# Position products over 128 rows instead of 96 in a two-layer attention kernel

**Trace summary.** One profiled execution on the slowest core, in us unless ns is written; L12 is line 12 of the kernel. 1 busy time (PEld: TensorE's weight loads), 2 busy tenths in 40 slices (PEclk: granted clock), 3 DMA queues, 4 the chain that ended last, 5 costly groups with the idle time before them and its releaser, 6 DMA issues.

```text
span 348.2 us, 4355 instructions; the slowest of 8 cores (339.1 to 348.2 us)
## 1 busy us (share of the span) xinstructions
PE 316.3 (91%) x1627; PEld 172.0 (49%) x1627; DVE 217.5 (62%) x299; ACT 239.0 (69%) x285; POOL 42.1 (12%) x46
## 2 busy tenths in 40 slices
PE   2799997999999999999799998599999999999980
PEld 1478985444443333334578897333333444333440
DVE  2859634428496949693954963541949494966470
ACT  1257544899699999996134854379999999999520
POOL 6624103040320000000002510300000000000000
PEclk9998555999999999999957955599999999999985
DMA  6207885597495979300000698565878788820021
GB/s 186 51 0 112 185 134 94 186 169 121 73 114 94 115 97 113 45 2 0 1 3 0 96 183 150 91 190 83 112 102 107 104 105 112 104 40 0 2 68 30
DMA packets 14268, 31.11 MB, mean 89 GB/s; under 512 B 3320, under 2 KB 5176, under 8 KB 14240
## 3 DMA queue, kind: packets, MB, share of 16 engines
q1 hardware_dynamic: 12416, 24.68, 48.0%
q0 software_dynamic: 1712, 6.01, 5.5%
q10 hardware_dynamic: 112, 0.07, 0.1%
HBM read 7.94 MB, written 6.03 MB: 40 GB/s over the span
## 4 chain that ended last, share of the span: by engine, by line
PE 79%; DMA 7%; DVE 6%; SPq 2%; ACT 2%; issue 2%; ACTq 0%
PE scores L591 32%; PE acc L602 27%; PE scores L537 6%; DMA q<-split 5%; PE scores L579 4%; PE scores L503 3%; DMA qk_bias<-in_L_qk_bias 2%; DVE inverses L898 2%; PE acc L579 2%; DVE late L908 2%; PE acc L547 2%; PE scores L618 1%; SPq L416 1%; ACT probs_ring L763 1%; DVE sums L896 1%
## 5 line engine op out<-in xcount | busy, mean ns | idle before, releaser
L763 ACT ACTIVATE probs_ring<-scores 128x1024 f32<-128x1024 f32 x192 | 185.9, 1022 | 33.8 <-PE scores L591 33.8
L591 PE MATMUL scores<-q,k 128*128 128x512 f32 x384 | 117.5, 430 | 7.8 <-DMA q<-split 7.8
L591 PEld LDWEIGHTS scores<-q,k 128*128 128x128 f32 x384 | 66.8, 193 | 95.0 <-issue 41.6
L602 PE MATMUL acc<-probs_ring,v 128*32 128x512 f32 x768 | 103.3, 610 | 1.2 <-ACT probs_ring L763 1.2
L881 DVE CAST q<-q 112x2048 fp32r<-112x2048 f32 x36 | 42.7, 1242 | 25.2 <-DMA q<-split 16.0
L898 DVE RECIPROCAL inverses<-sums 128x512 f32<-128x512 f32 (+1 forms) x14 | 40.6, 2897 | 0.5
L908 DVE TENSOR_TENSOR late<-acc,inverses 32x512 f32<-32x512 f32 (+3 forms) x56 | 34.2, 611 | 1.8
L896 DVE LOAD_MASK_SELECT sums<-acc x28 | 0.3, 9 | 55.6 <-PE acc L602 55.6
L602 PEld LDWEIGHTS acc<-probs_ring,v 128*32 128x32 f32 x768 | 15.2, 108 | 37.9 <-issue 32.4
L485 POOL CAST q_parts<-q_parts 32x1024 fp32r<-32x1024 f32 x12 | 12.4, 1034 | 101.1 <-ACT q_parts L725 100.2
L579 PE MATMUL scores<-q_parts,tables 96*128 96x192 f32 x96 | 20.7, 387 | 1.6 <-issue 1.6
(11 more groups left out here) (85 smaller groups left out, 203.6 us busy)
## 6 DMA issues: line engine op xcount, KB each, us to landing
q<-split SPq DMA_DIRECT2D x24, 256.0 KB, 5.7
scratch_h<-q POOLq DMA_DIRECT2D x8, 640.0 KB, 7.1
q<-scratch_h SPq DMA_DIRECT2D x80, 64.0 KB
k<-late SPq DMA_DIRECT2D x36, 128.0 KB, 8.0
q<-q_parts SPq DMA_DIRECT2D x12, 256.0 KB, 7.1
q<-q_parts SPq DMA_DIRECT2D x12, 128.0 KB, 7.4
q<-q SPq DMA_DIRECT2D x16, 64.0 KB
x<-in_x SPq DMA_DIRECT2D x4, 192.0 KB, 4.6
```

Source lines behind the costliest of these rows:

```text
L591: last = nc.tensor.matmul(dst[:, half(n)], t.k[p % 2][:, e, bass.ts(KEY_TILES[s], 128)], t.q[p % 2][:, KEY_TILES[s] % VARIANTS, e, half(n) ...
L602: last = nc.tensor.matmul(t.acc[p % 2][VW * m:VW * (m + 1), :], t.v[:, p, KEY_TILES[s], HD * e:HD * e + VW], probs[:, e, half(n)], start=( ...
L763: nc.scalar.activation(t.probs[n % P_RING][:, e, :], score_buffer(t, m)[:], ACT.Exp, bias=-SHIFT).then_inc(S.exp_done, 1)
```

**Starting point.**

- time, median of 3 runs: 349.47 us (348.68 to 349.62)
- the profiled execution: 349.95 us, its span 348.2 us
- spans of the 8 cores: 339.1 to 348.2 us
- granted TensorE clock, mean of a core: 0.885 to 0.917
- busy share of the span: PE 91%, PEld 49%, ACT 69%, DVE 62%, POOL 12%
- chain of waits that ended last: PE 79%, DMA 7%, DVE 6%, SPq 2%, ACT 2%

**Reference program.**

```python
x = x + L0(_gn(x), ...)
x = x + L1(_gn(x), ...)          # as L0, with low-rank adapters on q, k and v

# one layer
attn = einsum('bqc,bkc->bqk', q * SCALE, k)
rel_h = einsum('bhwc,hkc->bhwk', r_q, Rh)      # Rh[h, k] = rel_pos_h[h - k + 31]
rel_w = einsum('bhwc,wkc->bhwk', r_q, Rw)
attn = softmax(attn + rel_h[..., :, None] + rel_w[..., None, :])
out = attn @ v @ proj_w + proj_b
```

**Change tried.**

`q_parts` and `tables` get 32 more rows, which are set to zero once, and the position products contract over all 128. `tables` is cleared whole, as before; the new rows of `q_parts` get a clearing of their own on GpSimd, for which TensorE waits. Nothing else writes these rows.

```diff
@@ class SharedSemaphores
+        self.padded = sem("padded")
@@ class Tiles
-        self.tables = sb("tables", [QROWS, 1 + 2 * TABLE], F32R)
+        self.tables = sb("tables", [128, 1 + 2 * TABLE], F32R)
...
-        self.q_parts = sb("q_parts", [QROWS, PAIRS, N], F32R)
+        self.q_parts = sb("q_parts", [128, PAIRS, N], F32R)
@@ set_tables
-    own = t.tables[:, 1:].rearrange("p (n b) -> p n b", b=2)[:, :, 0]
+    own = t.tables[0:QROWS, 1:].rearrange("p (n b) -> p n b", b=2)[:, :, 0]
@@ tensor_layer
     pe.wait_ge(W.table_set, 1)
+    pe.wait_ge(G.padded, 1)
     pe.wait_ge(S.qk_lo, Q_SPLITS)
@@ fast_program, GpSimd
         nc.gpsimd.memset(t.v[:, :, :, HD:HD + 1], 1.0).then_inc(G.ones_set, 1)
+        pool.wait_ge(G.ones_set, 1)
+        nc.gpsimd.memset(t.q_parts[QROWS:128].bitcast(F32), 0.0).then_inc(G.padded, 1)
+        pool.wait_ge(G.padded, 1)
         pool.wait_ge(G.onehot_loaded, 16)
```

**Predicted.** The prediction took TensorE to limit each layer in the stretch where the change acts. From 349.5 us it took 5.9 us for faster position products and added 1 us for the clearing: 344.6 us, predicted as 345.0 us, range 341.0 to 351.0 us.

**Outcome.** Run time went up by 1.3%.

The change makes the kernel slower. It takes 353.7 us (352.51 to 353.81, 4 runs) against 349.48 us before; the ratio is 1.0128, 95% interval 1.0093 to 1.0163. That is 4.2 us more, where 4.5 us less was forecast. In three of the executions after, the profiled one among them, one die was over 1% behind the other, and the ratio goes by the other two, 353.66 and 353.81 us; a fifth execution took 352.47 us.

What follows compares the result with a forecast made beforehand.

Steps and rivals of the forecast that it cites:

- zero rows hold the clock up: Position products: zero rows count as work of the array, so 128 rows keep the clock from falling from 1.00 to 0.50.
- a product saves 60 ns, 5.9 us in all: Position products: 154 ns each against 214 ns, about 55 in the first layer and 44 in the second, 3.3 and 2.6 us.
- the value products behind them get quicker but hide behind the copy: Value products after the position products: also quicker, but hidden behind the 9.16 us copy that lands last; no saving counted.
- all of it reaches the scores: From position products to scores: the whole 5.9 us saved in two layers was taken off the kernel's time.
- the clearing costs about 1 us at the start: Start: clearing on GpSimd, about 5.4 us, moves the k casts from 7.0 to 10.5 us, meeting small VectorE operations: about 1 us.
- The rival: Position products: the clock ignores rows, products stay at 214 ns, the start's collision remains, 350.5 us; no separate chance given.

**Why the prediction was wrong.**

The prediction was 345.0 us, from the 349.5 us of before; the kernel took 353.7 us, a ratio of 1.0128 (1.0093 to 1.0163).

**The main cause is what the change adds around the products, not the products.** With the clearing on GpSimd and TensorE's new wait, but the products still over 96 rows, the kernel took 353.25 us. It has two parts of like size, each measured alone: the clearing 1.6 us, the wait 2.0 us, each against 349.6 us for the kernel before in the same series. The ratios multiply to 1.0105, and both together measured 1.0111.

| kernel | time, us | ratio to before (95%) |
|---|---|---|
| clearing on GpSimd, no new TensorE wait, 96 rows | 351.21 | 1.0046 (1.0026 to 1.0066) |
| one new TensorE wait, nothing else | 351.6 | 1.0059 (1.0036 to 1.0082) |
| both, 96 rows | 353.25 | 1.0111 (1.0069 to 1.0152) |
| the change: both, 128 rows | 353.7 | 1.0128 (1.0093 to 1.0163) |
| clearing on VectorE, wait, 96 rows | 351.26 | 1.0056 (1.0035 to 1.0077) |
| clearing on VectorE, wait, 128 rows | 351.55 | 1.0076 (1.0049 to 1.0103) |

**That zero rows hold the clock up: right.** The clock was at 1.00 in most of the position products with 128 rows. With the same clearing and waits and 96 rows it fell to 0.50 in every core and stayed there.

**That a product saves 60 ns, 5.9 us in all: wrong, the mis-sized term.** The 154 ns for a product at the higher clock came from a count of 13 in a window of 2 us. Such a count takes in products that were running as the window opened: the products last 0.34 to 0.41 us and overlap. Counted in the same way at 0.50 there are 11 in 2 us, 182 ns; the forecast set a count for one clock beside a chain for the other. The chain of waits has it right, 16 products in 2.95 us, 184 ns, against 214 ns, so 30 ns are saved and not 60. For about 3 us of the stage the clock was also still at 0.50, in five of the eight cores in the first layer and in all in the second. From the first to the end of the last product it measured 13.47 and 13.26 us before, 12.08 and 12.30 us after: 1.4 and 1.0 us. (The number of products was not the trouble: in the second layer the clock fell near 200.1 us, which leaves about 50 products at 0.50 and not 44.)

**That the value products behind them get quicker but hide behind the copy: right.** The 24 of them went from 5.30 to 2.84 us, and the copy still ended the stage.

**That all of it reaches the scores: wrong.** From the first position product to the first scores it was 24.41 and 24.17 us before, 23.77 and 23.91 us after: 0.6 and 0.3 us. In between lie the sync queue's eight issues of the first h rows, 7.8 us from the eighth unit on, and then the copy of the w rows. From the first product to the first of these issues it was 7.2 and 7.0 us before and 6.7 and 6.9 us after, in the mean of the cores: up to there the clock had gained 0.5 us in the first layer and nearly nothing in the second, and what the products gained behind that point the queue hid. With four of these issues moved to GpSimd the stage fell to 23.64 and 23.66 us with 96 rows and to 23.14 and 22.83 us with 128; from the w rows' issue to the first scores it took 0.85 and 0.33 us longer behind the faster products. Even the 0.6 and 0.3 us of the change do not show in the time: at equal clearing 128 rows took 353.7 against 353.25 us and 351.55 against 351.26 us. Why not stays open; the intervals are about as wide as what is sought.

**That the clearing costs about 1 us at the start: too small.** Its length was right, 5.21 us where 5.4 us was estimated. But the forecast counted only the k casts beside the small operations near 11 us. In four of the eight cores the clearing itself held up VectorE's first scaling, by up to 1 us (1.15 us instead of 0.17 us), and all of GpSimd's work behind it moved under VectorE's norm, to 19.9 us. The q and k products began 1.9 us later; in time the clearing alone cost 1.6 us.

**The rival, that products stay at 214 ns and 350.5 us come out: not it.** The products got faster, and the loss was larger than this rival's.

**TensorE's wait was not priced at all.** It is one line of the diff and stands once in each layer of the main path and once in each of the fallback path, which is not taken. Alone it costs 2.0 us (351.6 against 349.6 us). About 0.9 us of it lie in the slowest span (medians 348.7 and 347.8 us), and the marks of the stage show 0.15 us of that, in the second layer. The other 1.1 us lie where the trace does not look: with a new TensorE wait the executions were 2.3 to 4.0 us longer than their slowest span, without one 1.75 to 1.91 us. The longest, 3.4 to 4.0 us, belong to the one kernel with two new waits a layer. A semaphore more, unused, does not do it (349.71 us, ratio 1.0008). What happens in that time, and where the rest of the 0.9 us goes, is not settled: no run moved the instructions without a wait, or a wait out of the fallback path.

**What to carry to other kernels.**

Price an addition by what it stands beside. A clearing on GpSimd costs what it blocks on VectorE, and the same clearing ahead of VectorE's first input cost nothing that could be measured (351.26 us with it, 351.6 us with the wait alone, ratios to before 1.0056 and 1.0059). Take the price of overlapping instructions from start to start in the chain, never from a count in a short window, and never a count on one side and a chain on the other. Ask at once which queue stands behind the stage. Compare the execution's time with the slowest span as well: a cost can sit outside every span.

**What the runs showed of the hardware.**

- The number of rows a product contracts over counts for TensorE's clock, zeros included. In position products of 192 columns it fell to 0.50 (1.2 GHz) and stayed there with 96 rows; with 128 rows it stayed at 1.00 (2.4 GHz) or came back to it after about 3 us. This held in both layers of all eight cores.
- A doubled clock took these products from 214 to 184 ns only, while it took the value products of 96 rows and the same 192 columns from some 213 to some 111 ns (24 in 5.30 and in 2.84 us). So at 1.00 something other than the clock sets the pace of the position products. They differ from the value products in how their operands lie in memory; no run tested whether that is the reason.
- The clearing of 32 x 6144 float32 took 5.21 us on GpSimd and 5.18 us on VectorE.
- A scaling on VectorE that met the clearing on GpSimd ended with it and not before: begun at 9.29, 9.76, 9.84 and 10.10 us on four cores, it ended at 10.43 or 10.44 us on each, and the clearing at 10.41 us.
- A wait of TensorE on a semaphore long set cost 2.0 us of 349.6 us, about 1.1 us of it outside the spans.
- Between the layers the clock is at 0.50 in some cores and at 1.00 in others of one execution of the same kernel. From the first moments product to the q and k products it is near 6.47 us in the former (6.48 us after) and 3.36 us in the latter. That is 3.1 us of the spread of the spans, 339.1 to 348.2 us before.
